# Transposing the inputs of a scan on VectorE in 32x32 blocks in place of TensorE

**Profile.** The page is one execution under the profiler, slowest core; times in us unless marked ns, Lnnn a source line. Parts: engine busy times, 40 slices in busy tenths (PEclk is TensorE's granted clock), DMA queues, the critical chain, the costliest instruction groups (busy, mean ns, idle before and its releaser), DMA issues.

```text
span 1548.4 us, 29450 instructions
## 1 busy us (share of the span) xinstructions
PE 1501.2 (97%) x8754; PEld 1317.9 (85%) x8754; DVE 1211.1 (78%) x2785; ACT 924.6 (60%) x2094; POOL 685.1 (44%) x1176
## 2 busy tenths in 40 slices
PE   6999999999978999999999999999999999999997
PEld 5788888888866988988989989989988988989886
DVE  3555666665436998999999999999999999999885
ACT  3333333343424776776776776676777777777765
POOL 1001010110005566566556556555665665665663
PEclk9999999999998999999999999999999999999999
DMA  4011111111000000000000000000000000000000
GB/s 148 28 41 41 41 41 41 43 38 55 14 24 1 21 22 28 26 22 27 24 24 24 24 24 24 24 27 21 24 27 20 24 27 22 22 27 24 25 25 25
DMA packets 48928, 46.69 MB, mean 30 GB/s; under 512 B 4336, under 2 KB 48624, under 8 KB 48880
## 3 DMA queue, kind: packets, MB, share of 16 engines
q1 hardware_dynamic: 48192, 45.96, 9.6%
q10 hardware_dynamic: 688, 0.13, 0.1%
HBM read 29.30 MB, written 16.78 MB: 30 GB/s over the span
## 4 chain that ended last, share of the span: by engine, by line
DVE 28%; POOL 16%; issue 14%; ACT 7%; PE 4%; POOLq 0%; DVEq 0%; ACTq 0%; DMA 0%
DVE h_q L150 6%; POOL h_q L1205 5%; POOL x_grid L1211 4%; DVE xT_lo L1467 3%; DVE x_tok L1470 2%; POOL h_q L1201 2%; POOL x_tok L1226 2%; DVE x_grid L135 2%; DVE x_tok L135 2%; ACT bank L1433 2%; DVE x_first L1461 2%; DVE x_tok L1522 2%; DVE x_tok L1474 2%; PE bank L1248 2%; ACT r_even L1383 2%
## 5 line engine op out<-in xcount | busy, mean ns | idle before, releaser
L1248 PE MATMUL bank<-guT_hi,xT_hi 128*128 128x512 f32 (+1 forms) x768 | 299.5, 390 | 0.0
L1248 PE MATMUL bank<-guT_hi,xT_lo 128*128 128x512 f32 (+1 forms) x768 | 287.8, 375 | 0.0
L1248 PE MATMUL bank<-guT_lo,xT_hi 128*128 128x512 f32 (+1 forms) x768 | 286.6, 373 | 0.0
L1201 POOL TENSOR_TENSOR h_q<-h_q,x_tok 128x64 f32<-128x64 f32 x128 | 37.6, 294 | 368.1 <-DVE h_q L150 368.1
L1344 PE MATMUL bank<-wdT_hi,hT_hi 128*128 128x256 f32 x640 | 180.9, 283 | 2.1 <-ACT hT_lo L1408 2.0
L1205 POOL TENSOR_TENSOR h_q<-h_q,x_tok 128x704 f32<-128x704 f32 x128 | 178.4, 1393 | 10.0
L1344 PE MATMUL bank<-wdT_hi,hT_lo 128*128 128x256 f32 x640 | 181.1, 283 | 0.0
L1344 PE MATMUL bank<-wdT_lo,hT_hi 128*128 128x256 f32 x640 | 180.9, 283 | 0.0
L305 POOL TENSOR_TENSOR r_even<-x_tok,Dbc 128x1024 f32 x14 | 33.8, 2413 | 324.5 <-PE bank L340 324.5
L1248 PEld LDWEIGHTS bank<-guT_lo,xT_hi 128*128 128x128 f32 x768 | 145.4, 189 | 21.7
L1248 PEld LDWEIGHTS bank<-guT_hi,xT_lo 128*128 128x128 f32 x768 | 144.5, 188 | 22.1
(11 more groups left out here) (207 smaller groups left out, 4410.4 us busy)
## 6 DMA issues: line engine op xcount, KB each, us to landing
out_dram<-r_even SPq DMA_DIRECT2D x124, 128.0 KB, 1.7
x_tok<-in_L_attn_x_dram SPq DMA_DIRECT2D x30, 512.0 KB, 3.6
r_even<-in_L_attn_x_dram SPq DMA_DIRECT2D x60, 128.0 KB, 2.1
r_even<-in_L_attn_x_dram SPq DMA_DIRECT2D x2, 512.0 KB, 5.6
w_all<-in_L_ffn_w_down_dram SPq DMA_DIRECT2D x1, 704.0 KB, 7.7
w_all<-in_L_ffn_w_gate_dram SPq DMA_DIRECT2D x1, 640.0 KB, 5.5
w_all<-in_L_ffn_w_up_dram SPq DMA_DIRECT2D x1, 640.0 KB, 6.6
x_first<-in_L_attn_x_dram SPq DMA_DIRECT2D x4, 128.0 KB, 2.1
```

The source lines that it names most:

```text
L1201: pool.tensor_tensor(blocks16(h_q[:, INNER:KCH * P]), blocks16(h_mag[:, INNER - KLAST:INNER]), spread(h_unit[:, prev.parity, (INNER - KLAS ...
L1248: mm = pe.matmul(flat[:, a:b], x[:, kh, :], w[:, kh, a:b], start=i == 0, stop=i == len(todo) - 1)
```

**Starting point.**

| | before |
|---|---|
| time, median of 3 runs | 1549.27 us (1548.06 to 1551.54) |
| the profiled execution, its own time | 1550.26 us |
| its span in the trace | 1548.4 us |
| TensorE (PE) busy | 1501.2 us, 97% |
| VectorE (DVE) busy | 1211.1 us, 78% |
| ScalarE (ACT) busy | 924.6 us, 60% |
| GpSimd (POOL) busy | 685.1 us, 44% |
| DMA | 48928 packets, 46.69 MB |

**Reference program.**

```python
def attn(x, W_u, b_u, W_g, b_g, A, Bm, Cm, D):
    u = gelu(x @ W_u.T + b_u) * sigmoid(x @ W_g.T + b_g)      # exact gelu
    uB = u @ Bm                                               # "btd,hd->tbh"
    s = 0
    for t in range(T):
        s = s @ A.T + uB[t]
        y[t] = s @ Cm.T + D
    return y

def ffn(x, w_gate, w_up, w_down):          # every operand fp4-quantised in blocks of 16, then dequantised
    h = silu(fp4_linear(x, w_gate)) * fp4_linear(x, w_up)
    return fp4_linear(h, w_down)

x = layernorm(x + attn(x, ...))
x = layernorm(x + ffn(x, ...))
```

**Patch.** The transposes leave TensorE. VectorE makes them, in blocks of 32x32, straight into the two XT banks, between the two halves of the gating product of the step before (x_turn). Such a transpose exchanges rows and columns only inside a block, so the load puts the rows into place: four loads a step, one for each 32 partitions, whose pieces are 64 features (256 bytes) of one chunk's row. The features come out as even and odd ones in the two banks, and the transposes of W_u and W_g take their columns in that order. The rows of even steps, to which GpSimd adds D, are now loaded a second time, in rows, directly into r_even. The first three steps load into slots of w_pair that are not used yet. VectorE's transpose waits for the load; GpSimd waits for its own rows and no longer for the turn.

```diff
--- before.py
+++ after.py
@@ -34,6 +34,7 @@
 PAIRS = STEPS // 2
 SQUARINGS = STEPS.bit_length() - 2
 QBLOCK = 16
+SQUARE = 32
 EPS = 1e-5
 GRID_MAX = 6.0
 SCALE_MIN = 1e-12
@@ -79,6 +80,8 @@
 
     x_rows = x_in.rearrange("b (c j) d -> (b c) j d", j=STEPS).rearrange("(k p) j d -> p k j d", p=P)
     out_rows = out.rearrange("b (c j) d -> (b c) j d", j=STEPS).rearrange("(k p) j d -> p k j d", p=P)
+    x_blocks = x_in.rearrange("b (c j) d -> (b c) j d", j=STEPS).rearrange("(a r) j (q e) -> q r a j e", r=SQUARE,
+                                                                            e=HALVES * SQUARE)
 
     with ExitStack() as whole:
         def allocator(stack):
@@ -108,7 +111,7 @@
             powT = sb("powT", [P, HALVES, DIM], side="right")
 
             scan_block(nc, allocator, sem, bank, w_pair, r_even, ident, Dbc, A2_hi, A2_lo, powT, x_tok, last_state,
-                       w_all, x_rows, W_u, b_u, W_g, b_g, A, Bm, Cm, D, w_gate, w_up, w_down)
+                       w_all, x_rows, x_blocks, W_u, b_u, W_g, b_g, A, Bm, Cm, D, w_gate, w_up, w_down)
 
             sb = allocator(whole)
             guT_hi = sb("guT_hi", [P, HALVES, 2 * INNER], F32R)
@@ -151,7 +154,7 @@
 
 
 def scan_block(nc, allocator, sem, bank, w_pair, r_even, ident, Dbc, A2_hi, A2_lo, powT, x_tok, last_state,
-               w_all, x_rows, W_u, b_u, W_g, b_g, A, Bm, Cm, D, w_gate, w_up, w_down):
+               w_all, x_rows, x_blocks, W_u, b_u, W_g, b_g, A, Bm, Cm, D, w_gate, w_up, w_down):
     with ExitStack() as stack:
         sb = allocator(stack)
 
@@ -180,6 +183,12 @@
         ACT_f = r_even[:, PAIRS - 4].rearrange("p k d -> p (k d)").rearrange("p (h n) -> p h n", h=HALVES)
         pow_m = scratch(PAIRS - 2, 0)
 
+        def squares(j=None):
+
+            slot = {0: 8, 1: 9, 2: 10}.get(j)
+            return x_tok[:, :, :].rearrange("p k d -> p (k d)") if slot is None else \
+                w_pair[:, slot].rearrange("p h c -> p (h c)")
+
         NB = PIECE // QBLOCK
         w_grid = w_pair[:, PAIRS - 1, 0, 0:PIECE]
         w_mag = w_pair[:, PAIRS - 1, 1, 0:PIECE]
@@ -200,6 +209,8 @@
         power_kept = sem("power_kept")
         power_t_kept = sem("power_t_kept")
         x_loaded = [sem(f"x_loaded{i}") for i in range(2)]
+        first_loaded = [sem(f"first_loaded{i}") for i in range(2)]
+        rows_loaded = sem("rows_loaded")
         x_turned = sem("x_turned")
         x_hi_ready = sem("x_hi_ready")
         x_lo_ready = sem("x_lo_ready")
@@ -229,6 +240,7 @@
         w_quantised = sem("w_quantised")
 
         XT, ZU, ZG, SB = 0, 2, 4, 6
+        LOADS = 16 * P // SQUARE
         SQ_M, SQ_T = SB, SB + 1
         CB = (ZU, ZG)
 
@@ -252,29 +264,39 @@
             def weight(i, w):
                 sp.dma_start(raw[i], w.rearrange("(h p) k -> p h k", p=P)).then_inc(weight_loaded[i], 16)
 
-            def load(dst, j, parity):
-                sp.dma_start(dst, one(x_rows[:, :, bass.ds(j, 1), :], "p k j d -> p k (j d)"))\
-                    .then_inc(x_loaded[parity], 16)
+            def load_rows(i):
+
+                dst = r_even[:, i, :, :] if isinstance(i, int) else one(r_even[:, bass.ds(i, 1), :, :], "p i k d -> p (i k) d")
+                j = 2 * i
+                sp.dma_start(dst, one(x_rows[:, :, bass.ds(j, 1), :], "p k j d -> p k (j d)")).then_inc(rows_loaded, 16)
+
+            def load_squares(j, parity, dst, loaded=x_loaded):
+
+                for q in range(P // SQUARE):
+                    part = dst[q * SQUARE:(q + 1) * SQUARE, :].rearrange("r (a e) -> r a e", e=HALVES * SQUARE)
+                    sp.dma_start(part, one(x_blocks[q, :, :, bass.ds(j, 1), :], "r a j e -> r a (j e)"))\
+                        .then_inc(loaded[parity], 16)
 
             def load_pair(i, last=False):
 
-                sp.wait_ge(x_plus_d, i + 1)
-                load(x_tok[:, :, :], 2 * i + 1, 1)
+                sp.wait_ge(x_turned, 2 * i + 1)
+                load_squares(2 * i + 1, 1, squares())
+                sp.wait_ge(x_plus_d, i)
+                load_rows(i)
                 if not last:
                     sp.wait_ge(x_turned, 2 * i + 2)
-                    load(x_tok[:, :, :], 2 * i + 2, 0)
+                    load_squares(2 * i + 2, 0, squares())
 
             weight(U_RAW, W_u)
             weight(G_RAW, W_g)
-            load(r_even[:, 0, :, :], 0, 0)
+            load_squares(0, 0, squares(0), first_loaded)
             weight(B_RAW, Bm)
             weight(A_RAW, A)
-            load(x_tok[:, :, :], 1, 1)
+            load_squares(1, 1, squares(1), first_loaded)
             weight(C_RAW, Cm)
-            sp.wait_ge(x_turned, 1)
-            load(r_even[:, 1, :, :], 2, 0)
-            sp.wait_ge(x_turned, 2)
-            load(x_tok[:, :, :], 3, 1)
+            load_rows(0)
+            load_squares(2, 0, squares(2))
+            load_squares(3, 1, squares())
             FULL, HALF = GU_TILES // 2, P // 2
             gu_rows = w_all[:, :, :].rearrange("p i c -> p (i c)")[:, 0:GU_ROWS].rearrange("p (t k) -> p t k", k=DIM)
             dn_rows = w_all[:, :, :].rearrange("p i c -> p (i c)")[:, GU_ROWS:GU_ROWS + DN_ROWS]\
@@ -288,7 +310,9 @@
             sp.dma_start(dn_rows, w_down.rearrange("(t p) k -> p t k", p=P)).then_inc(w_loaded, 16)
 
             sp.wait_ge(x_turned, 4)
-            load(x_tok[:, :, :], 4, 0)
+            load_squares(4, 0, squares())
+            sp.wait_ge(x_plus_d, 1)
+            load_rows(1)
             with sp.Fori(2, LAST) as i:
                 load_pair(i)
             load_pair(LAST, last=True)
@@ -301,16 +325,16 @@
                                pattern=[[-1, P]], channel_multiplier=1).then_inc(ident_ready, 1)
             pool.wait_ge(small_loaded, 48)
 
-            def plus_d(x, into):
-                pool.tensor_tensor(into, x, Dbc[:, :].unsqueeze(1).to_broadcast([P, GROUPS, DIM]),
+            def plus_d(i, rows):
+
+                pool.wait_ge(rows_loaded, 16 * (i + 1))
+                pool.tensor_tensor(rows, rows, Dbc[:, :].unsqueeze(1).to_broadcast([P, GROUPS, DIM]),
                                    ALU.add).then_inc(x_plus_d, 1)
 
             for i in range(2):
-                pool.wait_ge(x_turned, 2 * i + 1)
-                plus_d(r_even[:, i, :, :], r_even[:, i, :, :])
+                plus_d(i, r_even[:, i, :, :])
             with pool.Fori(2, PAIRS) as i:
-                pool.wait_ge(x_turned, 2 * i + 1)
-                plus_d(x_tok[:, :, :], one(r_even[:, bass.ds(i, 1), :, :], "p i k d -> p (i k) d"))
+                plus_d(i, one(r_even[:, bass.ds(i, 1), :, :], "p i k d -> p (i k) d"))
 
         def passes(pe, out, w, hi, lo, m, first, last, on=False):
 
@@ -328,17 +352,12 @@
                 for mh in range(HALVES):
                     for kh in range(HALVES):
                         at = kh * DIM + mh * P
-                        t = pe.transpose(bank[:, b, at:at + P], raw[i][:, mh, kh * P:(kh + 1) * P], ident[:, :])
+                        part = raw[i][:, mh, kh * P:(kh + 1) * P]
+                        if i in (U_RAW, G_RAW):
+
+                            part = raw[i][:, mh, :].rearrange("p (m h) -> p h m", h=HALVES)[:, kh, :]
+                        t = pe.transpose(bank[:, b, at:at + P], part, ident[:, :])
                 t.then_inc(weight_turned, 1)
-
-            def turn(j, m, p, x=x_tok):
-                pe.wait_ge(x_loaded[p], 16 * (m + 1))
-
-                need(pe, x_lo_ready, j)
-                for h in range(HALVES):
-                    for k in range(GROUPS):
-                        t = pe.transpose(bank[:, XT + h, k * P:(k + 1) * P], x[:, k, h * P:(h + 1) * P], ident[:, :])
-                t.then_inc(x_turned, 1)
 
             def project(j, squaring=None, after_products=False):
                 pe.wait_ge(x_lo_ready, j + 1)
@@ -412,18 +431,15 @@
             pe.wait_ge(ident_ready, 2)
             turn_weight(U_RAW, SB)
             turn_weight(G_RAW, SB + 1)
-            turn(0, 0, 0, r_even[:, 0])
             pe.wait_ge(weight_hi, 2)
             pe.wait_ge(weight_lo, 2)
             project(0)
             turn_weight(B_RAW, SB)
             turn_weight(A_RAW, SB + 1)
-            turn(1, 0, 1)
             project(1)
             pe.wait_ge(weight_hi, 3)
             pe.wait_ge(weight_lo, 3)
             turn_weight(C_RAW, SB)
-            turn(2, 1, 0, r_even[:, 1])
 
             pe.wait_ge(a_turned_kept, 1)
             pe.wait_ge(c_turned_kept, 1)
@@ -442,8 +458,6 @@
             direct(0)
 
             def body(i, squaring, quantising):
-                turn(2 * i + 1, i, 1)
-
                 if isinstance(i, int) and i == LAST:
                     need(pe, r_ready, 2 * i)
                 else:
@@ -454,8 +468,6 @@
                     add_a2(i - 1)
                 else:
                     pe.wait_ge(w_kept, 2)
-                if not isinstance(i, int) or i < LAST:
-                    turn(2 * i + 2, i + 1, 0)
                 project(2 * i + 1, squaring=i if squaring else None)
```

(27 more changed lines are left out.)

**After the run.** Faster: a run takes 1.3% less time than it did.

The kernel takes 1530.77 us (median of 4 runs, 1527.63 to 1531.17), against 1550.28 us before (4 runs): the ratio is 0.9866, with a 95% interval of 0.9843 to 0.9889. It is faster by 19.5 us. The profiled execution has a span of 1529.3 us, 19.1 us under the 1548.4 us of before.

A forecast was written before the change was run, and what follows sets the result against it. The prediction took TensorE, busy all of the time from 80 to 400 us, to bound the scan. It summed 1549 - 30 (transposes) + 3 (first load) + 2 (delays) = 1524 us, range 1515 to 1541 us.

The forecast's parts named there:

- TensorE bounds the scan, so what leaves its queue shortens the kernel: Scan, 80 to 400 us: TensorE is busy all the time, so removed work shortens the kernel unless another wait replaces it.
- The transposes are worth 29 x 1.04 = 30 us: Scan: eight transposes take 1.04 us of TensorE a step; 29 of 32 steps turned inside the pairs save 30 us.
- The start costs 3 us: Start-up: the first load, in 256-byte pieces with a Vector transpose behind it, comes 3 us later.
- A Vector transpose of about 1.23 us fits into VectorE's idle time: Before each second gating product: VectorE idles 2.0 to 2.2 us, so a 128x1024 transpose, about 1.23 us, should fit.
- The slack between the last kept row and the transposes: Scan: the last kept row ends at 257.55, the transposes begin at 257.69; an overrun there lands on TensorE.
- The addition moves in time and may hit a pass that matters: 2 us: Gpsimd's addition of D moves in time and may hit a Vector pass that matters; 2 us put for such delays.
- The load of a step in 2048 small packets takes 9.6 us at worst and fits into 10 us: Step loads: 2048 packets take about 9.6 us at worst; the tile is free about 10 us of an 11.4 us step.
- The strongest way to slower: Step loads: 256-byte packets cost more than 1 KB ones, loads take some 14 us, kernel about 1635 us; slower overall 0.10.

**Why the prediction came out right, and which of its terms were off.**

The main cause: TensorE was busy without a gap in the scan, and eight transposes a step left its queue. With GpSimd's addition of D held back by one more wait, until VectorE had made s_lo of the pair before, the kernel was 2.5 us ahead at the fifth step, and the 27 steps behind it gave 23.6 us, 0.88 us a step in the loops: 26.1 us. In the changed kernel as it stands GpSimd's addition of D, now at another time, gave 6.8 us of it back. 19.2 us are left; 19.5 us were measured (1530.77 us against 1550.28 us).

1. *TensorE bounds the scan, so what leaves its queue shortens the kernel.* Right. Before, it was busy for 320.00 of the 320 us from 80 to 400 us. In the kernel before with seven of the eight transposes left out of the loops, and nothing added, each step of the loops was 0.75 us shorter.

2. *The transposes are worth 29 x 1.04 = 30 us.* Mis-sized. 1.04 us is the time from the first transpose's start to the last one's modelled end. Matmuls overlap, so the price of a group is the shift of the next product's start. In the trace of before that is 257.91 to 258.70 us, 0.79 us, and the product behind it took 0.32 us to the next start instead of 0.23 us: together 0.88 us.

```profile
257.68 0.39 PE L320 MATMUL bank<-u_hi,wab_lo 128*128 128x512 f32 x1
257.91 1.04 PE L340 MATMUL bank<-ident,x_tok 128*128 128x128 f32 x8
258.70 0.48 PE L320 MATMUL bank<-x_hi,wu_hi 128*128 128x512 f32 x1
259.02 0.39 PE L320 MATMUL bank<-x_lo,wu_hi 128*128 128x512 f32 x1
259.25 0.40 PE L320 MATMUL bank<-x_hi,wu_lo 128*128 128x512 f32 x1
```

In the loops the steps gained just this once the addition was moved (a pair took 22.66 us and not 24.41 us). 29 x 0.88 = 25.5 us would have been the term. The kernel before with seven of the eight transposes left out gives 0.75 us a step, which is 0.86 us for all eight. By the Trainium skill, "TensorE: Matmul & The Clock Gate", section "Back-to-back issue gap", a sustained stream of 128-column products takes about 81 ns each, which would make 0.65 us of eight, an estimate. This case shows more, 0.88 us or 110 ns each, and the measurement decides.

3. *The start costs 3 us.* Wrong in sign for the first load: the first x_lo started at 10.86 us, 1.5 us earlier than before (12.36 us), since the load had landed by 8.51 us, and not 9.30 us, and the turn took VectorE 1.26 us and TensorE 1.97 us. 1.4 us were given back between the third and fourth step, where TensorE waited 1.5 us and not 0.6 us for ScalarE's copy of A and C, and 0.8 us for the kept rows. Before, transposes had filled part of that time. At the fourth step 0.5 us were left, at the fifth 2.6 us. Of the 2.0 us between them 1.35 us have nothing to do with transposes: TensorE sat idle ahead of its squaring products for a shorter time. The first row is of before, the second of the changed kernel.

```profile
64.67 1.97 PE L362 MATMUL bank<-w_pair,powT 128*128 128x256 f32 x8 [1.95 <-issue]
```

```profile
61.93 1.97 PE L381 MATMUL bank<-w_pair,powT 128*128 128x256 f32 x8 [0.60 <-issue]
```

"issue" means that the profile shows nothing that TensorE waited for. The stretch was 1.95 us long too with seven transposes left out of the kernel before, and 0.6 us in every kernel that has VectorE's transposes. Why it shrank stays open. Without it the start would have cost some 0.8 us, an estimate (1.35 less 0.5).

4. *A Vector transpose of about 1.23 us fits into VectorE's idle time.* Right: 1.25 us. With the addition of D moved, TensorE waited for no other engine from 60 to 400 us. The slack between the last kept row and the transposes, read as 257.55 to 257.69 us, was taken from the wrong row: 257.69 us is the start of their weight load, and the transposes begin at 257.91 us, 0.36 us after the kept row's end.

5. *The addition moves in time and may hit a pass that matters: 2 us.* The mechanism was right, the size was 6.8 us. Before, GpSimd added D right after TensorE's turn and met a pass of VectorE with slack behind it:

```profile
247.03 2.40 POOL L305 TENSOR_TENSOR r_even<-x_tok,Dbc 128x1024 f32 x1 [22.00 <-PE bank L340]
...
248.16 1.66 DVE L663 TENSOR_TENSOR w_pair<-w_all,w_pair 128x352 f32<-128x352 f32 x1
```

Now it starts when its own rows have landed, in queue behind four loads, and that is later in the pair. Ahead of steps 8 and 10 (the first is 0) it stretched the pass between the two keeps of r from 0.52 to 2.53 us, and TensorE, which waits for the second keep, lost 1.9 us each time. From the seventh pair on it stretched a pass ahead of the gating product (0.52 to 2.73 us), so that transpose, x_hi and ScalarE's keeping of w came later, and TensorE lost about 0.35 us a pair. The timeline of the end of step 7 and start of step 8, in the changed kernel:

```profile
124.24 0.68 DVE L645 TENSOR_TENSOR r_even<-bank,r_even 128x512 f32 x1
...
124.59 2.39 POOL L331 TENSOR_TENSOR r_even<-r_even,Dbc 128x1024 f32 x1 [23.06 <-DMA r_even<-in_L_attn_x_dram]
...
124.83 2.53 DVE L138 SCALAR_TENSOR_TENSOR w_pair<-w_pair 128x352 f32<-128x352 f32 x1
...
127.29 0.68 DVE L645 TENSOR_TENSOR r_even<-bank,r_even 128x512 f32 x1
...
128.19 0.49 PE L344 MATMUL bank<-x_hi,wu_hi 128*128 128x512 f32 x1 [1.70 <-DVE r_even L645]
```

The pass in the middle ends 0.38 us after GpSimd's; the second keep follows, and TensorE starts on its end after 1.70 us of waiting. With the addition held back until VectorE had made s_lo, this wait and the later ones were gone and the kernel took 1523.22 us. With the addition at the time that it has in the changed kernel, but over only 16 of its 1024 columns, it took 1523.87 us. The Trainium skill states in "SBUF — State Buffer", section "Who interferes with whom", that VectorE and GpSimd share one pair of ports under an exclusive lock: whoever issues first holds it for the whole instruction, and the other blocks in full. The traces agree: the pass did not slow down in proportion, it ended 0.38 us after GpSimd's (127.36 against 126.98 us). It goes the other way too: an addition that began while VectorE made u_lo took up to 2.88 us in place of 2.40 us.

6. *The load of a step in 2048 small packets takes 9.6 us at worst and fits into 10 us.* It fitted, with more room than that. Each of the four part loads landed 3.1 us after its issue, and the four issues take 1.9 us, so a step's load takes some 5 us (worked out from these two). The strongest way to slower, in which the small packets cost 14 us a step, did not come: the transposes' group in VectorE has 0.0 us of idle time before it, and with the addition moved as above, loads of 512 packets of 1 KB in place of 2048 of 256 bytes made the kernel no faster (1524.94 against 1523.22 us).

The row is of the changed kernel, from 60 to 400 us; its last number is that idle time.

```profile
L599 DVE STREAM_TRANSPOSE bank<-x_tok 128x1024 f32<-128x1024 f32 x28 | 35.1, 1252 | 0.0
```

The Trainium skill states in "DMA: Bandwidth & Descriptors", section "Specifications", that transfers need 512 bytes or more for line rate. The changed kernel's trace agrees in direction: 128 KB in pieces of 256 bytes landed 3.1 us after the issue, 128 KB in rows of 1 KB 2.1 us after it (medians; several of the former are under way at once). It did not lie on the path, as the queue had the better part of a step of 11.3 us for its work.

The sum was -30 + 3 + 2 = -25 us; the runs make of the same terms -25.5 - 0.5 + 6.8 = -19.2 us. The worth of the transposes was put 4.5 us too high, the start 3.5 us too dear and the addition 4.8 us too cheap. That the forecast was no more than 7 us off is in part luck: the first and the last of these errors add up to 9.3 us in the same direction, and the one on the start hid 3.5 us of them.

**What to carry to other kernels.**

- Price a group of matmuls that you take from a full TensorE by the shift of the next start (0.88 us here), not by its busy time (1.04 us).
- A change that moves the trigger of a GpSimd pass, here from the turn to a landing load, moves the stretch of time in which VectorE's passes with two SBUF inputs, and its casts, wait. Look in VectorE's timeline for what lies there, and bind the GpSimd pass to an event that is followed by slack: one wait was worth 7.6 us here, more than a third of the change's own gain.
- VectorE's 32x32 transposes can stand in for TensorE's where the load can put the rows into place and VectorE has idle time at the right spot.

**What the runs showed of the hardware.**

- VectorE's transpose of 128x1024 float32, read from SBUF at a stride of two elements and written into PSUM, takes 1.25 us, as long as an ordinary pass over that size (1.23 us).
- A VectorE pass over 352 elements with both inputs in SBUF that began within GpSimd's addition ended 0.37 to 0.39 us after it, whenever it had begun (1.65 to 2.74 us in place of 0.52 us). A cast of 512 elements from SBUF to SBUF was held too (1.61 us; alone, two take 0.75 us). Passes that read one input from PSUM were not: wholly within an addition, x_lo took its usual 1.22 us (before, first two rows) and a kept row its usual 0.68 us (changed kernel, next two).

```profile
11.42 2.34 POOL L305 TENSOR_TENSOR r_even<-r_even,Dbc 128x1024 f32<-128x1024 f32 x1 [9.93 <-PE bank L340]
12.36 1.22 DVE L582 TENSOR_TENSOR x_lo<-bank,x_hi 128x1024 fp32r<-128x1024 f32 x1 [4.64 <-ACT x_hi L483]
```

```profile
73.00 2.40 POOL L331 TENSOR_TENSOR r_even<-r_even,Dbc 128x1024 f32 x1 [8.84 <-DMA r_even<-in_L_attn_x_dram]
73.03 0.68 DVE L645 TENSOR_TENSOR r_even<-bank,r_even 128x512 f32<-128x512 f32 x1
```

- GpSimd's addition took 2.34 to 2.43 us as a rule. Seven of them in the changed kernel took 2.52 to 2.88 us: each began when a VectorE pass with both inputs in SBUF had 0.3 to 0.6 us left to run. The longest:

```profile
179.86 1.29 DVE L629 TENSOR_TENSOR u_lo<-u,u_hi 128x512 fp32r<-128x512 f32 x2
180.54 2.88 POOL L331 TENSOR_TENSOR r_even<-r_even,Dbc 128x1024 f32 x1 [25.52 <-DMA r_even<-in_L_attn_x_dram]
```

- Kernels with the same work at the end of the scan were granted different clocks there (0.84 or 0.85 in two, 1.00 in three, in one profile each, from 405 to 415 us); two kernels whose loops ended within 0.2 us of one another differed by 1.7 us in their times.
